# A two-layer block on one core: first-layer values laid out by head, one of four value products on GpSimd, the preparation inside the first layer's loop, double-buffered inverse corners

## The chip, the cores and the metric

One core of a Trainium2 chip (of eight) runs the whole program. The metric is the time of one execution on the device, in microseconds (us). The engines are PE (TensorE), DVE (VectorE), ACT (ScalarE), POOL (GpSimd) and SP (SyncE), which here issues all DMAs of the main path. Each engine works through its own list of instructions in order; semaphores tie the lists together.

## The reference

Input x is 4 x 1024 tokens of 128 numbers, float32 throughout. Cut to what matters:

```
xn = layernorm(x)
q, k, v = split(xn @ Wqkv.T)            # per token, 16 heads of 8
attn = softmax(q . k / 8 over the 16 heads of the same token) @ v
x = x + attn @ Wproj.T + bproj + fp4_linear(silu(fp4_linear(xn, w_gate)) * fp4_linear(xn, w_up), w_down)
xn = layernorm(x)
x = x + deltanet(xn) + moe(xn)
```

The first layer's attention is between the 16 heads of one token, so scores are 16 x 16 and values 16 x 8 for each token; it is done with products and sums on DVE, with a token in each partition. fp4_linear quantizes its input in blocks of 16 before the product. moe is a router with the best 4 of 16 experts (128 to 256 to 128, Gelu), computed densely. deltanet projects to 16 heads of 64, has a causal convolution of four taps on q, k and v, and a recurrence over the 1024 tokens of each of 4 sequences, with a state of 64 x 64 per head:

```
S = clip(a_t * S + b_t * (v_t - a_t * S k_t) k_t^T, -5, 5);  o_t = S q_t
out = (o * silu(gate)) @ Wo.T
```

The kernel computes it in chunks of 128 tokens, for which it inverts a triangular 128 x 128 matrix per head and sequence.

## The kernel before

**First layer.** The 32 tiles of 128 tokens are worked on in eight groups of four (GT = 4). The loop runs nine times: pass g does attention and feed-forward of group g, and the experts of group m = g - 1; the ninth pass has experts only. DVE's order in a pass (vector_layer0, L695 on): scores of four tiles (product L630, reduce L633), between them the router (L653 to L684, whose Exp ACT makes at L403), row maxima, hid = gated * up (L714), moments of the next group's x, quantization of hid (quantize, L244 to L255), softmax denominators, four value products (L643) with their reduces (L645), attn (L731), the first six steps of quantizing the next xn, x_new (L740), its moments, the last three steps of the quantization, xn2. In the value product v is read out of qkv with a stride, since a head's q, k and v lie side by side there (24 numbers per head). PE and ACT take up the expert work in 17 pieces, e = 0 to 16, and ACT_PIECES and PE_PIECES say behind which piece a step of the attention stands: Exp of the scores at e = 5 (L362), hid turned from e = 7 on, attn turned and the output product at e = 12, Sqrt for the second norm at e = 14. GpSimd adds up the experts (L280) in the order n = 1 to 16 and then adds the sum to X (L284). Two buffers of weighted expert outputs stand between ACT and GpSimd.

**Between the layers.** SP, ACT, DVE, PE and GpSimd wait for the last sum into X (s_moe). Then SP loads the second layer's weights, PE turns them, ACT copies them, SP stores them in HBM by chunk (w_d, wo_d); the gates of all tokens go through Exp, Ln, a running sum on PE, and back to HBM as rows (ab_d, g_d, gamma_d). When all is stored (PREP) the second layer's loop starts.

**Second layer.** The loop has 8 chunks of heads (two heads each), each with NS = 8 steps of 128 tokens: 8 filling steps, 56 main steps, 8 last ones without new keys, then draining ones. Step s works on several positions at once: keys and queries of a later chunk (kq_on), values and gate (vg_on), the inverse (solve_on), the output of the current one (out_on). The inverse of a 128 x 128 matrix is made from 32 x 32 blocks. GpSimd inverts these for four steps at once (invert_blocks, 480 pairs of L1244 and L1246 in all), in two pieces at s % 4 = 0 and 1; before it ACT copies and negates the blocks (L1458), after it ACT turns them back (L1431) and SP stores both forms (dinv_d, L1086 and L1102) and loads from them corner (L1115) and inv_t (L1118). PE then fills the rest from lower_b: half products (L1564), corner products (L1642), full products (L1689, L1726). lower_b and corner have one buffer, so SP waits for the full products (s_inv[1]) before it loads the next. A step of PE is the list in tensor_step, which begins with the half products; turning the keys (keys_turned, L1669) waits for their Silu (L1428) and stands ahead of the gate's projection (L1680). SP's list is sync_step.

## Time and profile before

| what | value |
|---|---|
| median of 3 runs | 2717.61 us (2715.39 to 2721.03) |
| the profiled execution | 2731.69 us, its span 2730.1 us |
| PE, PE weight loads | 2070.8 us (76%), 1665.5 us (61%) |
| DVE | 1840.7 us (67%) |
| ACT | 1524.6 us (56%) |
| GpSimd | 1067.1 us (39%) |
| granted TensorE clock, mean | 0.852 of full |
| DMA | 288.68 MB, 663850 packets, 106 GB/s over the span |

Busy time is the time in which an engine carries out instructions; the shares are means over stages with very different limits, so they don't say what bounds a stage. The chain of work that ended last has PE 29%, DVE 26%, issue 13%, POOL 11%, ACT 8%, DMA 7%, SPq 6%; its largest single pieces are the value product (DVE prod L643, 6%), the corner's transfer (5%) and the block inversion (POOL L1246 5%, L1244 4%).

### The profile page before, as it was taken

How to read it: one execution, taken by the hardware profiler on the slowest of the kernel's cores; microseconds unless marked ns; L12 is line 12 of the kernel's file. 1: busy time of each engine (PE TensorE's matmuls, PEld its weight loads, DVE VectorE, ACT ScalarE, POOL GpSimd, SP SyncE). 2: the span in 40 equal slices, each digit the busy share in tenths (PEclk: the TensorE clock that was granted, in tenths of full speed). 3: DMA queues.
4: the chain of work that ended last, by engine and by line, in shares of the span. 5: the costliest groups of instructions: out<-in, count | busy, mean ns of one | idle time of the engine just before them, and what ended most of it. 6: DMA issues, size and time to landing. Idle time of an engine off the chain costs nothing.

```text
span 2730.1 us, 56904 instructions
## 1 busy us (share of the span) xinstructions
PE 2070.8 (76%) x19734; PEld 1665.5 (61%) x19734; DVE 1840.7 (67%) x2822; ACT 1524.6 (56%) x3059; POOL 1067.1 (39%) x1408
## 2 busy tenths in 40 slices
PE   3387777777779445788888888888878888888786
PEld 1255555555556333677777777767667677767675
DVE  6897897897891144666767667667757667667432
ACT  2166466466465445666676566566566566566320
POOL 0033433433442205345445535535535534525510
PEclk9799899899898755798999788889888888888876
DMA  3000000000000344667676666666766776676543
GB/s 106 0 1 1 1 1 1 1 1 1 1 1 1 88 121 112 156 173 173 167 185 171 156 163 164 158 166 170 155 164 167 157 168 167 151 166 159 129 109 98
DMA packets 663850, 288.68 MB, mean 106 GB/s; under 512 B 220528, under 2 KB 648512, under 8 KB 663488
## 3 DMA queue, kind: packets, MB, share of 16 engines
q1 hardware_dynamic: 663488, 284.33, 42.6%
q8 instruction: 169, 2.77, 0.5%
q14 instruction: 193, 1.58, 0.2%
HBM read 141.66 MB, written 142.65 MB: 104 GB/s over the span
## 4 chain that ended last, share of the span: by engine, by line
PE 29%; DVE 26%; issue 13%; POOL 11%; ACT 8%; DMA 7%; SPq 6%; POOLq 1%; DVEq 0%; ACTq 0%
DVE prod L643 6%; DMA corner<-dinv_d 5%; POOL blocks_x L1246 5%; POOL block_prod L1244 4%; PE psum L1578 3%; PE psum L1528 3%; DVE attn L645 3%; PE psum L499 3%; SPq L1115 2%; PE psum L480 2%; PE psum L1575 2%; PE psum L471 2%; PE psum L1705 1%; PE psum L1604 1%; PE psum L1601 1%
## 5 line engine op out<-in xcount | busy, mean ns | idle before, releaser
L280 POOL TENSOR_TENSOR moe_sum<-moe_sum,weighted 128x512 f32<-128x512 f32 x128 | 263.5, 2058 | 486.4 <-ACT weighted L355 484.1
L499 PEld LDWEIGHTS psum<-w_all,hidden 128*128 128x128 f32 x2048 | 251.3, 194 | 76.1 <-issue 75.4
L480 PE MATMUL psum<-xn2T,w_all 128*128 128x512 f32 x512 | 264.1, 630 | 37.4 <-ACT hidden L339 37.4
L1246 POOL TENSOR_TENSOR blocks_x<-blocks_x,block_prod 128x30 f32<-128x30 f32 (+14 forms) x480 | 248.4, 518 | 44.6 <-issue 5.5
L499 PE MATMUL psum<-w_all,hidden 128*128 128x128 f32 x2048 | 252.5, 277 | 15.4 <-ACT hidden L339 15.4
L1244 POOL TENSOR_TENSOR block_prod<-blocks_l,blocks_x 128x30 f32<-128x30 f32 (+14 forms) x480 | 225.3, 469 | 36.4
L1264 POOL TENSOR_TENSOR rhs<-k_tok,neg_gamma 128x512 f32<-128x512 f32 x64 | 67.7, 1057 | 424.6 <-PE psum L1578 424.2
L339 ACT ACTIVATE hidden<-psum,b_t 128x512 f32<-128x512 f32 x256 | 172.9, 690 | 65.8 <-PE psum L480 64.9
L355 ACT ACTIVATE weighted<-psum,combine 128x128 f32<-128x128 f32 x480 | 136.5, 368 | 102.9 <-PE psum L499 102.9
L1474 ACT ACTIVATE decay<-decay,bias_s 128x128 f32<-128x128 f32 x512 | 156.5, 388 | 36.3 <-DVE bias_s L1920 36.3
L1528 PE MATMUL psum<-xn2T,w_kq 128*128 128x262 f32 x448 | 148.9, 489 | 33.9 <-DVE pmat L1963 33.9
L643 DVE TENSOR_TENSOR prod<-score,qkv 128x2048 f32<-128x2048 f32 x32 | 173.9, 5435 | 0.0
L1836 DVE SCALAR_TENSOR_TENSOR k_cols<-psum,conv_kq,k_cols 128x512 f32<-128x512 f32 x192 | 143.4, 747 | 31.6 <-ACT k_cols L1409 28.1
L1578 PE MATMUL psum<-rhs,inv_t 128*128 128x64 f32 x1024 | 164.0, 330 | 0.0
L1578 PEld LDWEIGHTS psum<-rhs,inv_t 128*128 128x128 f32 x1024 | 163.3, 250 | 0.0
L480 PEld LDWEIGHTS psum<-xn2T,w_all 128*128 128x128 f32 x512 | 94.2, 203 | 112.4 <-issue 52.5
L1256 POOL TENSOR_SCALAR_AFFINE_SELECT decay<-decay 128x1024 f32<-128x1024 f32 x64 | 69.9, 1092 | 227.6 <-DMA decay<-g_d 148.8
L1836 DVE SCALAR_TENSOR_TENSOR v_cols<-psum,conv_vg,v_cols 128x512 f32<-128x512 f32 x192 | 143.0, 745 | 23.1 <-ACT v_cols L1437 20.9
L1404 ACT ACTIVATE u_tok<-psum 128x512 f32<-128x512 f32 x64 | 38.2, 597 | 199.3 <-PE psum L1578 199.3
L1827 DVE TENSOR_REDUCE u_bound<-u_tok 128x64 f32<-128x512 f32 x64 | 43.8, 684 | 154.7 <-ACT u_tok L1404 151.6
L1836 DVE SCALAR_TENSOR_TENSOR q_cols<-psum,conv_kq,q_cols 128x512 f32<-128x512 f32 x192 | 142.9, 744 | 6.3 <-ACT q_cols L1414 4.2
L1528 PEld LDWEIGHTS psum<-xn2T,w_kq 128*128 128x128 f32 x448 | 104.2, 244 | 55.0 <-DVE pmat L1963 35.7
(261 smaller groups left out, 5122.6 us busy)
## 6 DMA issues: line engine op xcount, KB each, us to landing
decay<-g_d SPq DMA_DIRECT2D x65, 512.0 KB, 9.6
lower_d<-lower SPq DMA_DIRECT2D x64, 512.0 KB, 4.0
lower_b<-lower_d SPq DMA_DIRECT2D x64, 512.0 KB, 7.2
y_in<-y_d SPq DMA_DIRECT2D x65, 256.0 KB, 3.6
q_cols_d<-q_cols SPq DMA_DIRECT2D x64, 256.0 KB, 2.6
k_rows_d<-k_tok SPq DMA_DIRECT2D x64, 256.0 KB, 3.3
gamma<-gamma_d SPq DMA_DIRECT2D x128, 128.0 KB, 6.4
v_gate_d<-gate SPq DMA_DIRECT2D x64, 256.0 KB, 2.5
```

The costliest lines, as they stand in the source:

```text
L280: g_.tensor_tensor(moe_sum[:], moe_sum[:], weighted[:, n % 2], ALU.add).then_inc(s_acc, 1)
L339: a.activation(hidden[:, e % 3, k, :], H1_BANKS[u % 3][:, :], ACT.Gelu, bias=b1_t[:, u:u + 1]).then_inc(s_hg, 1)
L355: last = a.activation(dst[:, i, :], src[:, i * P:(i + 1) * P], ACT.Copy, scale=combine[:, m % 2, i, e:e + 1])
L480: t_.matmul(H1_BANKS[u % 3][:, :], w1_all[:, e, k * P:(k + 1) * P], xn2T[:, m * GTOK:(m + 1) * GTOK], start=True, stop=True).then_inc(s_h1, 1)
L499: last = t_.matmul(bank[:, i * P:(i + 1) * P], hidden[:, e % 3, k, i * P:(i + 1) * P], w2_all[:, e * HT + k, :], start=(k == 0), stop=(k = ...
L643: link(v.tensor_tensor(prod[:, i % 2, :].rearrange("p (h d g) -> p h d g", h=HEADS0, d=DH0), p.to_broadcast(wide), x_v.to_broadcast(wide), ...
L1244: then(g.tensor_tensor(prod, blocks_l[:, j, j + 1:BL][:, :, None].to_broadcast([P, m, j]), blocks_x[:, j, 0:j][:, None, :].to_broadcast([P ...
L1246: then(g.tensor_tensor(blocks_x[:, j + 1:BL, 0:j], blocks_x[:, j + 1:BL, 0:j], prod, ALU.subtract))
L1474: last = x.activation(decay[:, s % 2, i, :], decay[:, s % 2, i, :], ACT.Exp, bias=bias_s[:, i:i + 1])
L1528: last = t_.matmul(extended(bank_pair)[:, 2 * j:2 * j + 2, :], w, x_s[:, 2 * j:2 * j + 2, s * P - HALO:(s + 1) * P], start=True, stop=True)
L1578: last = t_.matmul(P7[:, col(HP * b + h, DH)], inv_t[:, sl, h * B + b, :], rhs[:, sl, h, b, 0, :], start=False, stop=(b == B - 1 and h == ...
L1836: v.scalar_tensor_tensor(out=dst, in0=extended(bank_pair)[:, :, k:k + P], scalar=at, in1=dst, op0=ALU.mult, op1=ALU.add).then_inc(chain if ...
```

## The change

- qkv's layout: ACT copies the turned Wqkv with the output columns permuted, so that q and k lie as 16 heads of 8 each and v lies as 8 x 16 (head innermost). Scores and values read them so.
- The value product of a group's first tile is made by GpSimd into a buffer of its own (prod_g), after the fifth expert sum (in the first group right after x_plus). DVE makes tiles 1, 2, 3 and then reduces tile 0.
- DVE's order: the first score product of the next group ahead of xn2; a second tile's scores ahead of the router's logits; the quantization of the next xn whole ahead of x_new.
- The second layer's weights are loaded, turned and stored during the first group; the gates' preparation is spread over the ninth pass; the first chunk's loads are issued ahead of the wait for s_moe.
- corner and lower_b get two buffers. SP loads both after the half products of the running step; at s % 4 = 2 the corners and inverses come after the stores of the inverted blocks, which have a semaphore each.
- Within a step: the last load of blocks moves from the end of step 3 of 4 to the next step's beginning, ACT's copy of the blocks moves behind the Silu of the keys, Silu's table is loaded ahead of the copy of u, PE's gate projection goes ahead of the turn of the keys, DVE makes the last query tap before the value taps.

The diff, cut to its core:

```
+            def value_products(g):
+                pool.wait_ge(s_prob, g + 1)
+                if g:
+                    pool.wait_ge(s_attn, g)
+                for i in range(1):
+                    g_.tensor_tensor(prod_g[:, i, :].rearrange("p (h d g) -> p h d g", h=HEADS0, d=DH0),
+                                     *value_operands(g, i), ALU.mult).then_inc(s_pv, 1)
...
                     for n in range(1, SUMS):
+                        if n == 6 and g < NG:
+                            value_products(g)
...
-            copy_weights(wqkvT[:], 0, TP[:, 0:3 * D])
+            by_head = TP[:, 0:3 * D].rearrange("p (h c) -> p h c", c=3 * DH0)
...
+            a.activation(wqkvT[:, 2 * D:3 * D].rearrange("p (d h) -> p h d", d=DH0),
+                         by_head[:, :, 2 * DH0:3 * DH0], ACT.Copy).then_inc(s_tc, 1)
...
                 if l0:
-                    scores(g, 0)
+                    if g == 0:
+                        score_products(g, 0)
+                    score_sums(0)
+                    score_products(g, 1)
+                    score_sums(1)
                 if m >= 0:
                     router_logits(m)
                 if l0:
-                    scores(g, 1)
+                    score_products(g, 2)
+                    score_sums(2)
+                if not l0:
+                    floor_gates(dve)
                 if m >= 0:
                     router_combine(m)
+                if not l0:
+                    finish_gates(dve)
...
-                    for i in range(GT):
+                    for i in (1, 2, 3, 0):
                         values(g, i)
...
-                    quantize_xn(g + 1, (0, 6))
+                    quantize_xn(g + 1, (0, 9))
...
-                    quantize_xn(g + 1, (6, 9))
+                    score_products(g + 1, 0)
...
+        lower_b = sb1("lower_b", [P, 2, NI, P])
+        corner = sb1("corner", [P, 2, NI, 2 * BL])
...
+            if z.sub_on and s % 4 == 0:
+                sp.wait_ge(s_st_low, nth(a - 1, 16))
+                waited(sp)
+                load_blocks(sp, lower_d[c, NS - 1:NS] if s == 0 else lower_d[c + 1, s - 1:s], 3)
+            if z.vg_on:
+                sp.wait_ge(s_nt, nth(b1))
+                sp.wait_ge(s_st_low, nth(m, 16))
+                waited(sp)
+                sp.dma_start(lower_b[:, z.sm % 2], lower_rows(z.cm, z.sm)).then_inc(s_ld_lower, 16)
+                if s % 4 != 2:
+                    load_corners(sp, z)
+                    load_inverses(sp, z)
...
-            if z.vg_on:
-                sp.wait_ge(s_inv[1], nth(b1))
...
+                sp.wait_ge(s_st_x, 16 * (z.group + 2))
                 waited(sp)
+                load_corners(sp, z)
...
+            if z.sub_on and s % 4 == 2:
+                sp.wait_ge(s_st_xt, 16 * (z.group + 2))
+                waited(sp)
+                load_inverses(sp, z)
...
+        def load_inverses(sp, z):
+            mine = slice((z.sm % 4) * QB * NI, (z.sm % 4 + 1) * QB * NI)
+            if z.out_on:
+                sp.wait_ge(s_u, nth(z.n))
...
+            if z.kq_on:
+                x.preload_act_table_set("silu_and_others")
...
+                    if g == 0 and e < 10:
+                        turn_weights(pe, e)
+                    if not l0 and e == 2:
+                        sum_gates(pe)
+                    if not l0 and e == 3:
+                        turn_sums(pe)
+                    if not l0 and e == 8:
+                        turn_gates(pe)
...
             value_projection(z)
+            gate_projection(z)
             keys_turned(z)
-            gate_projection(z)
```

## Rows read from the trace of the kernel before

**Rows 1.** Stages: span; then busy us (instructions) of PE, PEld, DVE, ACT, POOL; clock, DMA share, GB/s.
```profile
527.10:629.50 102.40, 77.79 (x425) 55.73 (x424) 87.61 (x79) 61.70 (x131) 40.27 (x19) 0.92 0.00 1
829.00:911.10 82.10, 74.99 (x425) 54.92 (x423) 9.66 (x31) 54.37 (x127) 30.58 (x24) 0.94 0.00 1
1116.30:2532.40 1416.10, 1184.54 (x14175) 1008.23 (x14176) 971.51 (x1887) 886.83 (x1736) 662.35 (x1084) 0.87 0.68 165
```

**Rows 2.** Single lines: count, shortest/median/longest in ns, first and last start.
```profile
L740 DVE TENSOR_TENSOR x_new<-x_plus,psum x8: 686/689/690, 122.1 to 829.1; 128x512 f32<-128x512 f32 x8
L643 DVE TENSOR_TENSOR prod<-score,qkv x32: 5175/5262/6255, 83.6 to 812.8; 128x2048 f32<-128x2048 f32 x32
L630 DVE TENSOR_TENSOR prod<-qkv x32: 2279/2283/2697, 41.2 to 766.9; 128x2048 f32<-128x2048 f32 x32
L633 DVE TENSOR_REDUCE score<-prod x32: 2285/2286/2287, 43.5 to 769.2; 128x256 f32<-128x2048 f32 x32
L280 POOL TENSOR_TENSOR moe_sum<-moe_sum,weighted x128: 1259/1272/6417, 153.2 to 908.4; 128x512 f32<-128x512 f32 x128
L1264 POOL TENSOR_TENSOR rhs<-k_tok,neg_gamma x64: 1056/1057/1060, 1084.1 to 2650.9; 128x512 f32<-128x512 f32 x64
```

**Rows 3.** Timeline, a period with DVE and GpSimd at once: start, length, instruction.
```profile
502.86 6.25 DVE L643 TENSOR_TENSOR prod<-score,qkv 128x2048 f32<-128x2048 f32 x1
...
511.34 6.41 POOL L280 TENSOR_TENSOR moe_sum<-moe_sum,weighted 128x512 f32<-128x512 f32 x1 [1.08 <-ACT weighted L355]
```

**Rows 4.** Timeline of the same period, PE and DVE; in brackets the idle time before.
```profile
485.43 0.90 PE L421 MATMUL psum<-ident,hid 128*128 128x128 f32 x3 [5.46 <-DVE hid L255]
519.71 1.12 PE L421 MATMUL psum<-ident,attn 128*128 128x128 f32 x4 [9.63 <-DVE attn L731]
...
527.13 0.69 DVE L740 TENSOR_TENSOR x_new<-x_plus,psum 128x512 f32<-128x512 f32 x1 [4.62 <-PE psum L510]
```

**Rows 5.** Timeline of the same period, ACT's Exp of scores and GpSimd's sums.
```profile
472.44 1.06 ACT L362 ACTIVATE score<-score 128x1024 f32<-128x1024 f32 x1
...
478.70 5.20 POOL L280 TENSOR_TENSOR moe_sum<-moe_sum,weighted 128x512 f32<-128x512 f32 x2 [6.23 <-ACT weighted L355]
```

**Rows 6.** Timeline at the end of the first layer and the start of the second.
```profile
909.78 1.26 POOL L284 TENSOR_TENSOR X<-X,moe_sum 128x512 f32<-128x512 f32 x1
...
970.01 0.78 ACT L1409 ACTIVATE k_cols<-psum,conv_kq 128x512 f32<-128x512 f32 x1 [33.43 <-PE psum L1526]
```

**Rows 7.** PE's waits from 1131 to 2550: for what, total us, times, longest.
```profile
PE psum L1564 <- DMA corner<-dinv_d: 79.8, 31, 5.5
PE psum L1669 <- ACT k_cols L1428: 47.3, 48, 1.1
PE psum L1715 <- DVE q_cols L1836: 40.8, 56, 4.9
...
PE psum L1564 <- issue: 12.8, 4, 4.0
```

**Rows 8.** Single main steps and one stretch of four, columns as in rows 1.
```profile
1388.80:1408.90 20.10, 18.36 (x256) 15.52 (x255) 16.81 (x33) 13.92 (x29) 4.43 (x4) 1.00 0.69 191
...
1557.70:1586.00 28.30, 25.73 (x255) 22.19 (x255) 15.61 (x31) 16.32 (x30) 16.84 (x30) 0.71 0.62 163
...
1315.00:1408.90 93.90, 81.24 (x1021) 69.02 (x1021) 69.49 (x133) 62.50 (x121) 47.46 (x78) 0.91 0.67 173
```

**Rows 9.** Timeline: one round of the block inversion, ACT and SP's issues.
```profile
1419.18 0.37 SPq L1179 DMA_DIRECT2D blocks_l<-lower_d  x1
...
1423.69 1.96 ACT L1458 ACTIVATE blocks_x<-blocks_l 128x1024 f32<-128x1024 f32 x1
...
1465.17 0.33 SPq L1086 DMA_DIRECT2D dinv_d<-blocks_x  x1
```

**Rows 10.** DMA issues from 1131 to 2550: count, KB each, median us to landing.
```profile
dinv_d<-blocks_x SPq DMA_DIRECT2D x14, 512.0 KB, 7.3
...
corner<-dinv_d SPq DMA_DIRECT2D x57, 32.0 KB, 5.3
```

More of the change, by code:

```diff
@@ new lines, in sum_gates, with turn_sums, turn_gates @@
+        def sum_gates(pe):
+            pe.wait_ge(s_const, 5)
+            pe.wait_ge(s_prep_a, 2)
+            nc.tensor.matmul(BANK_A[:, :], tri[:], log_ab[:, :, 0:H1], start=True, stop=True).then_inc(s_prep_t, 1)
+        def turn_sums(pe):
+            pe.wait_ge(s_prep_v, 3)
+            for j in range(4):
+                last = nc.tensor.transpose(BANK_B[:, col(j)], neg_g[:, j, :], ident[:])
+            last.then_inc(s_prep_t, 1)
+        def turn_gates(pe):
+            pe.wait_ge(s_prep_v, 5)
+            pe.wait_ge(s_prep_a, 5)
+            for m, bank in enumerate((BANK_A, BANK_B)):
```

291 lines of the change are left out of this document (156 added, 135 removed).

## The prediction

> **What bounds the kernel now.** I read the busy times stage by stage first [rows 1]. The run has three parts: the first layer (eight groups of four token tiles, then one pass that has only the last group's experts), a preparation between the layers, and the loop over the second layer's chunks. In a steady first-layer period of 102.4 us DVE is busy 87.6 and PE 77.8. The eight additions of x_new mark the periods; seven of them take 829.1 - 122.1 = 707.0 us [rows 2]. Next, what ends PE's idle time in such a period: PE waits 5.46 us for the quantized hidden and 9.63 us for attn, both of DVE [rows 4]. So the group is bound by DVE from the attention to attn, and between x_new and the router's Exp by PE and ACT. Then the gap: the last sum into X starts at 909.78 and the second layer's first Identity at 970.01, after 33.43 idle [rows 6].
>
> The 56 main steps of the second layer take 1416.1 us, 25.3 each, with a granted clock of 0.87 [rows 1]. What PE waits for is in the table of waits [rows 7]: corners 79.8 + issue 12.8 (SP hands the corner's transfer out late, so I count both there), the activated keys 47.3, the query taps 40.8. Single steps [rows 8] show a second price: a step without such a wait took 20.1 us at clock 1.00, the one after a 2.80 us corner wait 28.3 us at 0.71, so part of it ran at the 1.2 GHz level instead of 2.4; PE's busy time for the same 255 matmuls went from 18.4 to 25.7. Four steps are one cycle of the block inversion: 1416.1 / 14 = 101.2 on average, 93.9 in the stretch of four that I show.
>
> **The change, part by part.** The sum is made against the profiled execution, 2731.7 us (span 2730.1), which is 14.1 us or 0.5% above the median 2717.6; I take the gain over unchanged.
>
> *Value product, new order of v.* Before, each value product reads v with 96 bytes from element to element and takes 5.26 us; the score product, as long and with contiguous runs, takes 2.28; a reduce of the scores 2.29 [rows 2]. After, v is stored head by head inside, the rows of the weight copy being permuted once. No trace shows this product with contiguous v: bounds 2.28 to 5.26. I take 2.28, since output, count and type are those of L630. Per group 4 x 5.26 = 21.0 us of products become 3 x 2.28 = 6.8: 14.2 off DVE; the four reduces stay. The Trainium skill (SBUF — State Buffer, "Door 1: The DMA port swizzle", the note on cachelines) says that an access pattern pays when each access enters a new 16-byte line; the row agrees in sign. Without that rule the sum would keep 5.26 for three tiles, the fourth rival below.
>
> *GpSimd's product.* Its duration is bounded by four times a 512-element GpSimd product with a broadcast operand, 4 x 1.06 = 4.2, and four times the sum L280, 4 x 1.27 = 5.1 [rows 2]; I take 4.6. It isn't free: a value product on DVE that started with GpSimd at work took 6.25 instead of 5.26, and a GpSimd sum that met one took 6.41 instead of 1.27 [rows 3]. Whichever has begun keeps the other out to its end. So I charge DVE with the whole 4.6 us. The Trainium skill (SBUF — State Buffer, "SBUF: two separate sides") states just this, an exclusive lock of a shared port pair for the whole instruction, and speaks against this edit: 2.28 us of DVE are bought with up to 4.6. Its page GPSIMD Engine Reference, "Elementwise — side-by-side cycle accounting", gives 4.497 us for a 2048-element tensor_tensor; by it the charge would be 4.5.
> When does it run? It waits for the Exp of the scores (472.44 to 473.50, 48.8 us after x_new at 424.7) and stands behind the fifth expert's sum, at 478.70 [rows 5]. The Exp sits in ACT's order at e = 5 and doesn't move. By then DVE, 4.6 us ahead (next item), has nearly finished quantizing hid, so the stall falls after hid, on xn and the first value product. Behind the product on POOL is the sixth sum; ACT's eighth weighting waits for it, over 10 us later, free.
>
> *Order on DVE.* The last three steps of quantizing xn move ahead of x_new (2.1 us into a 4.62 us wait [rows 4]); the first score product moves into the wait for std2; a second tile's scores go ahead of the router's logits. The router's Exp stays where PE and ACT put it, but DVE then has one tile of scores (4.57 us) less to do behind it.
> *New period, by position after x_new.* DVE: hid at 60.7 - 4.6 = 56.1; attn at 94.9 - 4.6 - 14.2 + 4.6 = 80.7. PE: it came to the turn of attn at 85.4 and waited; with the hid wait down by 4.6 it comes at 80.8. The two meet. From the turn to x_new it took 7.4 [rows 4], so the period is 80.8 + 7.4 = 88.2, less 1 to 2 us because PE ran slowly after both waits: 87 (85 to 91). Late next is PE, no longer DVE. Five steady periods at 87, first and last at 86 and 84: 605 instead of 707.0, -102. The first group has no expert work and is DVE's: -14.2 + 4.6, -10.
>
> *Preparation into the loop.* The weights' turns run in the first group, where PE, ACT and SP have nothing of the experts to do: free; they delay the Exp there by six copies out of PSUM, under a quantization of hid that DVE does meanwhile; if that cover is gone, by some 4 us. The gates' part goes into the last expert pass, which is PE's: 75.0 busy of 82.1 [rows 1]. It adds 13 matmuls and transposes, Exp and Ln ahead of the experts, and one change of ACT's table and back with three passes between: by estimate 3, 3 and 2 us of PE's time: +8 (5 to 12). Its 24 stores are issued some 15 to 20 us before the end. DVE's long reciprocal lies beside PE. The gap goes: from 911.1 to 970.0 [rows 1, 6], less 1 for GpSimd's memsets: -58. If the cover failed, that is, if the last stores landed late, up to 20 of it would come back.
>
> *Main loop.* Corners and lower_b get a second buffer and are issued after the half products, a step ahead: waits of 92.6 us go in three of four steps. The gate projection now fills the wait for the activated keys (47.3), the query taps no longer queue behind the value taps (40.8), Silu's table is loaded under the wait for u. SP now waits early in a step for half products and u; behind it stand the stores of y and gamma's loads, which aren't due for 5 us more. What is late next is the inversion. The copy of the blocks ended at 1425.65, 16.7 us into its step, and the store of the result was issued at 1465.17, 39.5 later: GpSimd without a pause [rows 9]. The copy moves ahead but must await its load, whose issue, at 1419.18, was 10.3 us into the step [rows 8, 9]; with 2 to 3 us to land it can end at 14.7. Then 14.7 + 39.5 = 54.2, store landed +7.3, corners +5.3 [rows 10]: the fourth step starts at 67 after the first. Steps of 24 (ACT stands still for the copy's load), 20 and 20 would start it at 64, so PE still waits 3 us once in four, and the fourth step takes about 23, partly at the lower clock: 90 per four steps instead of 101.2: 14 x 11.2 = -157. The last seven steps: -5. Filling steps: 0, they are paced by a chain through DVE and ACT.
>
> **Sum:** -102 - 10 + 8 - 58 - 157 - 5 = -324. 2717.6 - 324 = 2393.6 us.
>
> **Rivals.**
> 1. The inversion ring holds the loop: ACT's wait in the first step, the stores and the late corners leave 97 per four steps. For it: the ring's 67 us is above three fast steps, and after each wait the clock falls. Against: 93.9 was reached with the old waits in place [rows 8]. Main loop -59: 2492.
> 2. Every step reaches the fast step, 20.1 to 21, 84 in four: -241 instead of -157: 2310. For it: PE's own work is 18.4. Against: the 67.
> 3. GpSimd gets the port while DVE still quantizes hid: hid 4.6 late, PE's wait returns, period 92: +35, 2429. It needs the fifth sum 3 us earlier than I place it.
> 4. The value product stays at 5.26 (the stride wasn't its cause): attn 9 us later, period 96, +63 +9: 2466.
> 5. Slower than before: SP's in-order queue. Its new waits stand ahead of the y store, gamma and, a step later, the lower store, on which the block load, the copy and the whole ring depend. If each turn through them adds up, the loop, not the first layer, decides: outside it 324 - 157 = 167 is gained, so the kernel is slower once a main step is above 25.3 + 3.0 = 28.3 us, every step what a step after a bad wait is today; at 29.5 it gives 2785. Against: DMA and SP kept up with 20.1 us steps.
> The change not doing what it says would be the preparation still outside: 20 us at most, inside the range.
>
> **Chances.** Forecast (2340 to 2450) 0.50; rival 1 0.18; rival 2 0.15; rival 3 0.06; rival 4 0.06; rival 5 0.03; nothing measurable 0.02. The range for 8 in 10 goes from rival 2's side to rival 1's: 2305 to 2490. A measurement tells about 0.2% from no change; faster 0.95, same 0.02, slower 0.03.
>
> **What would show it.** Right: attn product near 2.3 us on DVE; additions of x_new 85 to 91 apart; PE's wait for attn near nothing; under 3 us between the last X sum and the second layer's first Identity; corner waits about once in four steps; clock in the main loop at 0.92 or more. Wrong: a GpSimd product above 5.1 us or a hid wait above 5; corner waits in every step, PE waiting on ACT's block copies, or longer landings at a DMA share above 0.85.

## The result, and the profile after

| | before | after |
|---|---|---|
| median of 4 runs each | 2719.32 us (2715.39 to 2722.94) | 2552.88 us (2545.18 to 2555.94) |
| ratio | | 0.9384, 95% interval 0.9357 to 0.9410 |
| span of the profiled execution | 2730.1 us | 2549.1 us |
| granted clock, mean | 0.852 | 0.884 |

The kernel became 166 us faster, where 324 was forecast: the sign was right, the time missed the range on the slow side by 63 us. The two profiled spans differ by 181.0 us; the one before lay above its median, so the differences of stages below carry some 10 us of uncertainty.

The stages of after, bounded by the same events as before. Columns as in [rows 1]: up to the first x_new; the seven periods to the last; the last expert pass with the second layer's filling; the 56 main steps; the rest.

```profile
0.00:111.46 111.46, 45.48 (x149) 28.29 (x150) 81.28 (x76) 28.75 (x52) 9.66 (x13) 0.86 0.52 134
111.46:716.63 605.17, 523.40 (x2877) 380.29 (x2876) 541.09 (x529) 417.94 (x888) 242.34 (x134) 0.97 0.00 1
716.63:949.29 232.66, 151.63 (x938) 114.25 (x937) 98.99 (x190) 140.60 (x291) 77.24 (x103) 0.77 0.32 75
949.29:2364.27 1414.98, 1136.76 (x14176) 984.02 (x14175) 963.87 (x1888) 876.80 (x1738) 662.73 (x1084) 0.88 0.67 165
2364.27:2549.10 184.83, 135.61 (x1599) 117.28 (x1598) 76.39 (x134) 46.40 (x91) 52.23 (x83) 0.79 0.45 119
```

| part | before | after | difference | forecast |
|---|---|---|---|---|
| start to the first x_new | 122.1 | 111.5 | -10.6 | -10 |
| seven periods | 707.0 | 605.2 | -101.8 | -102 |
| last expert pass, to the end of the last X sum | 81.9 | 86.7 | +4.7 | +8 |
| gap up to the second layer's first Identity | 59.0 | 1.3 | -57.7 | -58 |
| filling steps | 146.3 | 144.7 | -1.7 | 0 |
| 56 main steps | 1416.1 | 1415.0 | -1.1 | -157 |
| last seven steps | 134.0 | 120.9 | -13.0 | -5 |
| the rest | 63.7 | 63.9 | +0.2 | 0 |

One row carries the whole miss. Outside the main loop the forecast's own terms come to -167, and -179.9 was measured. In the loop, 157 us were forecast and 1 came. That 1 is a balance of two changes: TensorE's busy time fell from 1184.5 us [rows 1] to 1136.8, since less of it ran at the lower clock, and its idle time rose by 47. What TensorE waits for in the loop (line, for what: total us, times, longest), to be read against [rows 7]:

```profile
PE psum L1821 <- ACT full_prod L1548: 107.0, 32, 14.4
PE psum L1784 <- DVE inv_t L2104: 68.4, 56, 1.5
PE psum L1659 <- DMA corner<-dinv_d: 34.7, 13, 4.6
PE psum L1670 <- ACT w_cols L1564: 28.0, 24, 1.5
PE psum L1659 <- issue: 22.5, 6, 5.2
```

The waits for activated keys and for query taps are gone, and those for corners fell from 31 times to 13. In their place stand the full product, and each step's own chain of corner products (1.2 us in each of 56 steps); 28 us for the w columns come on top. In the kernel before, the lines that answer to the first two had small sums:

```profile
PE psum L1726 <- ACT full_prod L1462: 27.7, 14, 2.0
...
PE psum L1689 <- DVE inv_t L1999: 7.9, 19, 0.7
```

The full product's eviction is late because ACT itself stands still, once in each round of the inversion (four steps); 101 of PE's 107.0 us fall in that step:

```profile
ACT blocks_x L1517 <- DMA blocks_l<-lower_d: 107.3, 14, 14.1
```

The mean lengths of the four steps of a round, from one start of the half products to the next:

| s % 4 | 0 | 1 | 2 | 3 | four |
|---|---|---|---|---|---|
| before | 27.7 | 22.4 | 27.1 | 23.9 | 101.1 |
| forecast | 24 | 20 | 23, the wait for corners in it | 23 | 90 |
| after | 32.5 | 19.9 | 24.8 | 23.9 | 101.1 |

Step 0 alone is 8.5 us above the forecast. One round, whose step 0 starts at 1649.19, shows what happens in it (start, length, instruction; in brackets the idle time before):

```profile
1657.96 0.41 SPq L1137 DMA_DIRECT2D decay<-g_d  x1
1658.99 0.37 SPq L1259 DMA_DIRECT2D blocks_l<-lower_d  x1
1659.70 2.53 SPq L1155 DMA_DIRECT2D lower_b<-lower_d  x1
1662.42 5.57 SPq L1244 DMA_DIRECT2D corner<-dinv_d  x2
...
1668.19 1.94 ACT L1517 ACTIVATE blocks_x<-blocks_l 128x1024 f32<-128x1024 f32 x1 [8.60 <-DMA blocks_l<-lower_d]
...
1673.62 1.94 PE L1821 MATMUL psum<-inv_t,full_prod 64*64 64x64 f32 x16 [8.84 <-ACT full_prod L1548]
1675.49 2.08 PE L1832 MATMUL psum<-q_cols,k_cols 64*128 64x128 f32 x16
...
1710.61 3.20 SPq L1162 DMA_DIRECT2D dinv_d<-blocks_x  x1
...
1722.53 1.20 SPq L1244 DMA_DIRECT2D corner<-dinv_d  x2
```

SP issues the 128 KB load of the blocks at 1658.99, and ACT gets it only at 1668.19, 9.2 us later. For 8.60 us ACT stands still, and behind its copy stand the evictions of values, square, gate, keys and of the full product, for which PE waits 8.84 us, and then runs three lines at nearly twice their duration (L1832 takes 1.16 us one step earlier, 2.08 here). The landings in the loop (count, KB, median us from issue to landing):

```profile
decay<-g_d SPq DMA_DIRECT2D x56, 512.0 KB, 9.8
lower_b<-lower_d SPq DMA_DIRECT2D x56, 512.0 KB, 10.8
dinv_d<-blocks_x SPq DMA_DIRECT2D x14, 512.0 KB, 10.9
blocks_l<-lower_d SPq DMA_DIRECT2D x14, 128.0 KB, 9.3
corner<-dinv_d SPq DMA_DIRECT2D x56, 32.0 KB, 7.6
```

The kernel before had [rows 10] for the inverses' store and the corner, and for the others:

```profile
decay<-g_d SPq DMA_DIRECT2D x56, 512.0 KB, 9.6
lower_b<-lower_d SPq DMA_DIRECT2D x56, 512.0 KB, 7.5
...
blocks_l<-lower_d SPq DMA_DIRECT2D x14, 128.0 KB, 2.8
```

The forecast added up a ring: from the blocks' copy over the inversion, its store and the corners to the start of the round's fourth step (s % 4 = 3). Its parts in both kernels, means of 14 rounds in us:

| part of the ring | forecast | before | after |
|---|---|---|---|
| the copy of the blocks ends, from the start of step 0 | 14.7 | 19.5 | 21.6 |
| GpSimd's inversion, up to the issue of its store | 39.5 | 41.3 | 40.6 |
| the store lands | 7.3 | 6.7 | 10.2 |
| up to the corners' issue | 0 | 5.2 | 0.3 |
| up to the start of the fourth step | 5.3 | 4.6 | 4.5 |
| sum | 66.8 | 77.3 | 77.2 |

So the ring was as long before as after. The change did take out the 5.2 us between store and corners, and gave them back at the copy and at the store's landing. The corner loads of this step land in some 4 us in after; the 7.6 above is the median of all steps.

### The profile page after: what moved, and what is told of

The parts are those of the page before. It is cut to its first block, busy times and chain, and to the rows that moved or that the text cites. A ratio compares the mean times of both kernels' runs of the same rounds, so it can differ in the third digit from the quotient of the medians.

```text
span 2549.1 us, 57042 instructions
## 1 busy us (share of the span) xinstructions
PE 1992.9 (78%) x19734; PEld 1624.1 (64%) x19734; DVE 1761.6 (69%) x2816; ACT 1510.5 (59%) x3058; POOL 1044.2 (41%) x1417
## 4 chain that ended last, share of the span: by engine, by line
PE 21%; SPq 16%; DVE 16%; issue 14%; DMA 13%; POOL 11%; ACT 7%; POOLq 1%; ACTq 0%; DVEq 0%
DMA blocks_l<-lower_d 5%; DMA dinv_d<-blocks_x 5%; POOL blocks_x L1326 5%; PE psum L543 4%; POOL block_prod L1324 4%; SPq L1244 4%; PE psum L524 4%; SPq L1253 2%; DMA lower_d<-lower 2%; DVE attn L700 2%; SPq L1213 2%; PE psum L515 2%; DVE prod L698 2%; PE psum L1623 2%; PE psum L1800 1%
## 5 line engine op out<-in xcount | busy, mean ns | idle before, releaser
L306 POOL TENSOR_TENSOR moe_sum<-moe_sum,weighted 128x512 f32<-128x512 f32 x128 | 199.1, 1555 | 417.4 <-ACT weighted L389 414.5
L543 PEld LDWEIGHTS psum<-w_all,hidden 128*128 128x128 f32 x2048 | 260.3, 200 | 74.4 <-issue 72.8
L524 PE MATMUL psum<-xn2T,w_all 128*128 128x512 f32 x512 | 250.2, 600 | 41.5 <-ACT hidden L373 41.5
L543 PE MATMUL psum<-w_all,hidden 128*128 128x128 f32 x2048 | 262.5, 284 | 15.4 <-ACT hidden L373 15.4
L1326 POOL TENSOR_TENSOR blocks_x<-blocks_x,block_prod 128x30 f32<-128x30 f32 (+14 forms) x480 | 248.4, 518 | 37.6
L1821 PE MATMUL psum<-inv_t,full_prod 64*64 64x64 f32 x1024 | 86.8, 246 | 127.8 <-ACT full_prod L1548 119.5
L1821 PEld LDWEIGHTS psum<-inv_t,full_prod 64*64 64x64 f32 x1024 | 78.2, 159 | 136.9 <-SPq L1078 95.4
L524 PEld LDWEIGHTS psum<-xn2T,w_all 128*128 128x128 f32 x512 | 88.6, 192 | 110.5 <-ACT hidden L373 54.7
L1673 PE MATMUL psum<-rhs,inv_t 128*128 128x64 f32 x1024 | 154.4, 317 | 0.0
L1673 PEld LDWEIGHTS psum<-rhs,inv_t 128*128 128x128 f32 x1024 | 153.5, 237 | 0.0
L1336 POOL TENSOR_SCALAR_AFFINE_SELECT decay<-decay 128x1024 f32<-128x1024 f32 x64 | 69.8, 1091 | 177.5 <-DMA decay<-g_d 141.1
L1784 PE MATMUL psum<-corner,lower_b 64*64 64x64 f32 x1024 | 72.1, 221 | 75.1 <-DVE inv_t L2104 75.1
```

The lines of the kernel that those rows point to most:

```text
L306: g_.tensor_tensor(moe_sum[:], moe_sum[:], weighted[:, n % 2], ALU.add).then_inc(s_acc, 1)
L524: t_.matmul(H1_BANKS[u % 3][:, :], w1_all[:, e, k * P:(k + 1) * P], xn2T[:, m * GTOK:(m + 1) * GTOK], start=True, stop=True).then_inc(s_h1, 1)
L543: last = t_.matmul(bank[:, i * P:(i + 1) * P], hidden[:, e % 3, k, i * P:(i + 1) * P], w2_all[:, e * HT + k, :], start=(k == 0), stop=(k = ...
L1326: then(g.tensor_tensor(blocks_x[:, j + 1:BL, 0:j], blocks_x[:, j + 1:BL, 0:j], prod, ALU.subtract))
L1673: last = t_.matmul(P7[:, col(HP * b + h, DH)], inv_t[:, sl, h * B + b, :], rhs[:, sl, h, b, 0, :], start=False, stop=(b == B - 1 and h == ...
L1821: last = t_.matmul(PC[0:2 * BL, 1, col(i, 2 * BL)], full_prod[low, i, :], inv_t[low, nx, i, low], start=True, stop=True)
```

## The experiments

Each ran beside the kernel before on one chip, but not all on the same chip (e1 to e4 and e9 to e11 on one, e5 to e8 on a second, e12 on a third), so times of different groups are compared by the ratio to before. "The loop" is the 56 main steps of the one profiled execution. Kernels with the same code in it differ by 9 us (before 1416.1 and e4 1424.9; after 1415.0, e7 1411.6, e5 1405.6), in one pair by 22 (e9 and e10), so a difference under some 20 us in the loop alone tells little.

**First question: is it the blocks' load?**

*e1_blocks_first.* SP issues the last load of blocks ahead of the decay's:

```
+            if z.sub_on and s % 4 == 0:
+                ... load_blocks(sp, lower_d[...], 3)
             if z.kq_on:
                 ... load_decay(sp, c + 1 + (s + 1) // NS, (s + 1) % NS)
-            if z.sub_on and s % 4 == 0:
-                ... load_blocks(sp, lower_d[...], 3)
```

> One edit in the changed kernel: at s % 4 = 0 SP issues the last load of blocks ahead of the decay load, not behind it. Theory A (the load queues behind the 512 KB of decay, lands after 9.3 us instead of the 2.8 of before, and ACT stands still for it, 107 us in the main loop): landing back to 3 to 4 us, ACT's wait below 40 us, the 56 main steps fall from 1415 us to about 1330, the kernel to about 2465. Rival B (the early loads of corners and lower_b have filled the queues, whatever the order): landing stays near 9 us, the time within 10 us of 2553. Rival C (the place of the copy in ACT's order is what costs): the wait shrinks but the main steps stay above 1390.

*e2_copy_late.* ACT's copy of the blocks goes back to its old place, behind the Silu of the queries (L1544), SP as in after.

> One edit in the changed kernel: ACT's copy of the blocks goes back behind the Silu of the queries. Theory A: ACT arrives some 5 us later at the copy, so most of its standing still goes (below 30 us), but the copy ends no earlier than before and the inversion starts as late: the main steps fall by 20 to 60 us. Rival C: main steps near 1330. If the inversion ring alone sets the loop: within 10 us of 2553.

*e3_both.* Both edits.

> Both edits together. Theory A: no better than the load ahead alone, perhaps 10 to 20 us worse since the inversion starts later. Rival C: better than either, main steps below 1310.

| | time, us | ratio to before [95%] | loop | 128 KB load lands | four steps |
|---|---|---|---|---|---|
| after | 2552.9 | 0.9384 [0.9357, 0.9410] | 1415.0 | 9.3 | 32.5, 19.9, 24.8, 23.9 |
| e1 | 2509.5 | 0.9241 [0.9195, 0.9288] | 1381.6 | 2.7 | 26.8, 21.2, 27.8, 22.9 |
| e2 | 2520.4 | 0.9299 [0.9275, 0.9324] | 1384.7 | 9.3 | 32.0, 20.0, 25.6, 21.2 |
| e3 | 2504.9 | 0.9254 [0.9226, 0.9283] | 1375.0 | 2.6 | 26.8, 21.5, 27.4, 22.6 |

Exchanging two issues of SP brings the landing from 9.3 back to 2.7 us, though both transfers are as large as before. So the load waits behind the 512 KB broadcast of the decay, issued 1 us ahead of it in after. The Trainium skill (DMA: Bandwidth & Descriptors, "Two DMAs through the same engine are not ordered") says that within one queue of an engine descriptors start in order but overlap; the two landings agree with that. The copy now ends 16.7 us into its step instead of 21.6, step 0 is 5.7 us shorter, and the loop 33 us; theory A had 85, and the forecast's ring would have given 155. Step 2 became 3 us longer: ACT now waits there for GpSimd, six times (29.3 us for the turned copy L1520 in e1; 39.1, seven times, in e3), and PE behind it for the full product. In e2, where the late load has less behind it on ACT, the loop gains about as much, though ACT's waits for the load fell only from 107.3 to 77.9 us and not below the 30 that theory A expected. The two edits together gain no more than the first alone that the intervals could tell. So the load was a cause, and a second one stands close behind it.

*e4_old_loop.* First layer, preparation and filling of after, but the main loop with one buffer of lower_b and corner and all orders of before (SP, ACT, PE, DVE).

> The changed kernel with the second layer's steps as before the change (one buffer of corner and lower_b used, loads behind the full products, old order on SP, ACT, PE and DVE); the first layer and the preparation as changed. If the two parts are separate, as the traces say: 56 main steps of 1416 us, last ones of 134, the kernel 2551 to 2570, so that the loop's edits are worth the 13 us of the last steps at most. If the changed loop has a gain of its own that something else ate: clearly slower, 2600 or more.

2566.2 us, ratio 0.9471 [0.9428, 0.9514]; loop 1424.9, the last seven steps 130.9. The waits of before are back: corners 75 us in sum, query taps 53, activated keys 49. So all that the change does to the second layer's loop is worth 20 us (1555.8 against 1535.9 for the 56 and the seven steps; 24 by the two ratios, whose intervals are apart), somewhat more than the 13 expected, and the first layer and the preparation carry the rest.

**Second question: what holds the loop once the blocks are in time?**

*e6_half_ring*, on top of e1: 15 of the 30 pairs of the inversion are left out, so the inverses are not the true ones.

```
-        SUB_SPLIT = (range(1, 16), range(16, BL - 1), ())
+        SUB_SPLIT = (range(1, 16, 2), range(17, BL - 1, 2), ())
```

> The changed kernel with the last load of blocks ahead of the decay load, and with half of the pairs of the block inversion left out (15 of 30, so the inverses and all that is computed from them are not the reference's): GpSimd's inversion takes about 20 us in place of 39. It asks what holds the main loop once the blocks come in time (56 steps in 1381.6 us, four steps in 98.7). Ring (the way from the blocks' copy over the inversion to the corners holds the loop, and the low clock of TensorE only follows its waits): waits for GpSimd and for the corners go, 56 steps of 19.8 us plus 24 us at the loop's turns, 1135 to 1180 us, and of the 18 steps whose 16 inv_t products take 3.51 us instead of 1.90 few are left. Clock (a third of the steps runs at the lower clock whatever the waits): waits go, but the 18 slow steps stay, each some 4 us longer: 1210 to 1260 us. Queue (the long issues and landings of SP's transfers hold the loop, not the inversion): above 1330 us, with waits for corners still there.

2468.6 us, ratio 0.9132 [0.9095, 0.9170]; loop 1344.2. With GpSimd's 20 us gone from the ring the loop lost 37 us, and no more: its steps are 24.9, 22.1, 24.5, 24.5. PE's wait for corners didn't fall, it rose from 37.6 to 55.3 us, and nearly all of it (54) stands ahead of the fourth step, whose corners come after the store of the inverses. One such step, from 1459.07; GpSimd's last product had ended at 1456.46:

```profile
1467.45 0.70 SPq L1137 DMA_DIRECT2D decay<-g_d  x1
1468.34 0.50 SPq L1155 DMA_DIRECT2D lower_b<-lower_d  x1
1469.11 4.99 SPq L1162 DMA_DIRECT2D dinv_d<-blocks_x  x1
...
1482.62 1.20 SPq L1244 DMA_DIRECT2D corner<-dinv_d  x2
...
1485.69 1.06 PE L1659 MATMUL psum<-corner,lower_b 32*32 32x32 f32 x32 [6.23 <-DMA corner<-dinv_d]
```

The inverses are ready before the step begins, yet SP comes to their store only 10 us into it, right behind 1 MB of decay and lower_b; the store lands after 11.9 us in the median (10.9 in after, 5.8 in e1), and only then can the corners be issued. In the other steps of a round the corners' own issue is held up behind the same 1 MB: in the step before this one it kept SP for 6.57 us. That is what the queue theory expected, but the transfer that pays most is the store.

*e8_back_late*, on top of e1: ACT's turned copy back (L1520) stands behind the full product's eviction, and SP loads the corners ahead of the store that waits for that copy.

> The changed kernel with the last load of blocks ahead of the decay load, and ScalarE's turned copy of the inverses moved behind the eviction of the full product, the corners' loads ahead of that copy's store on SP. Ring in order (ScalarE waits for GpSimd in a place where the value tokens, the square, the gate and the full product's eviction stand behind it): the waits of TensorE for the full product (49.9 us) and for SP's queue (26 us) fall by half or more, the loop goes from 1381.6 to about 1345 us and the kernel from 2509.5 to about 2475 us. Ring in length (the inversion itself ends too late for the corners): the same time as before, the wait only turns up at the corners: 2505 to 2515 us.

2523.5 us, ratio 0.9318 [0.9267, 0.9370]; loop 1399.6. ACT's wait for GpSimd fell from 29.3 to 5.6 us, but PE waits 75.9 us for corners instead of 37.6, and ACT 46.1 for blocks instead of 41.0. The order theory (1345 us in the loop) is out. The length theory had it right that the wait would only turn up at the corners; its 2505 to 2515 us were passed by 8, with a ratio whose interval overlaps that of e1.

*e9_corners_first.* SP's head of a step in the order blocks, corners, lower_b, inverses, decay:

```
             if z.vg_on:
                 ... waits for s_nt, s_st_low
+                if s % 4 != 2:
+                    load_corners(sp, z)
                 sp.dma_start(lower_b[:, z.sm % 2], ...)
                 if s % 4 != 2:
-                    load_corners(sp, z)
                     load_inverses(sp, z)
+            if z.kq_on:
+                ... load_decay(...)
```

> The changed kernel with SP's order at the head of a step turned round: blocks, corners, lower_b, inverses, and the decay load last (it was decay, blocks, lower_b, corners, inverses). Nothing is left out. Queue (the small loads land 8 to 10 us late because 1 MB of decay and lower_b is issued just ahead of them, and a step can't be shorter than that): the 32 KB corner lands in 3 to 4 us instead of 7 to 9, SP's corner issue shrinks from 5 to 6 us to about 1.3, the waits for corners fall from 37.6 us to under 15, and the main loop goes from 1381.6 us (blocks first alone) to 1330 to 1350 us; the kernel 2465 to 2480 us. Ring (the inversion's length holds the loop once the blocks come in time): waits move to the next link, loop 1375 to 1385 us, kernel 2505 us. Rival (decay now lands too late for the mask and the Exp): waits for decay appear on GpSimd and ScalarE, loop above 1390 us.

*e11_corners_half.* The same, with the half inversion of e6.

> The same order of SP's loads as in the run beside it, and half of the pairs of the block inversion left out (what is computed from the inverses is not the reference's). With blocks first alone, the half inversion took the loop from 1381.6 to 1344.2 us, and left 55.3 us of waits for corners. Queue: those waits go too, the loop falls to 1285 to 1310 us, which is the forecast's own figure (90 per four steps, 1260) plus what the lower clock takes. Ring: with the order mended as well the loop is the same as the run beside it less 37 us. Clock: about a third of the steps keep 16 inv_t products of 3.51 us instead of 1.90, whatever is waited for.

| | time, us | ratio [95%] | loop | 32 KB corner lands | PE's wait for corners |
|---|---|---|---|---|---|
| e1 | 2509.5 | 0.9241 [0.9195, 0.9288] | 1381.6 | 9.5 | 37.6 |
| e9 | 2490.0 | 0.9190 [0.9158, 0.9223] | 1359.7 | 2.4 | none listed |
| e6 | 2468.6 | 0.9132 [0.9095, 0.9170] | 1344.2 | 9.3 | 55.3 |
| e11 | 2425.3 | 0.8949 [0.8917, 0.8982] | 1312.5 | not shown | 8.6 |

The landings in e9:

```profile
lower_b<-lower_d SPq DMA_DIRECT2D x56, 512.0 KB, 4.9
decay<-g_d SPq DMA_DIRECT2D x56, 512.0 KB, 9.2
dinv_d<-blocks_x SPq DMA_DIRECT2D x14, 512.0 KB, 2.8
corner<-dinv_d SPq DMA_DIRECT2D x56, 32.0 KB, 2.4
```

The corner lands in 2.4 us, lower_b in 4.9 instead of 10.6, and the decay, now last, takes no longer than it did first. The longest issue of a corner fell from 5.3 to 1.7 us. The transfers behind the decay pay for it: against e1, gamma lands in 7.5 us instead of 4.4, the gate's store in 6.6 instead of 4.5, the queries' in 7.1 instead of 4.5, and GpSimd's waits for the decay rise from 77.5 to 126.9 us. With the half inversion the new order is worth 32 us in the loop, and the kernels' intervals are far apart (e6, e11). With the full one it is 22, less than the 30 to 50 expected, and the intervals of e1 and e9 overlap, so there the gain is likely and not certain. Half of the inversion is worth 37 us in the old order and 47 in the new one: each hides a part of the other. e11's 1312.5 lies just above the queue theory's 1285 to 1310 and below the ring's 1322. One bunch is left in it: at s % 4 = 2 the store of the inverses still goes behind lower_b and decay, and lands in 10.2 us; an order with that store ahead wasn't run.

In e9 ACT waits for GpSimd as long as in e1 (29.9 us, six times), and step 2 is again the longest, 27.5. The traces show why, and it isn't the inversion's length alone. A round starts at every fourth step, the loop turns at every eighth, and at its first step GpSimd's list has the check of the state's clip (check_clip: a flag is made, loaded and branched on) between the step's own work and the inversion. A round of e9 that starts at 1322.4:

```profile
1335.58 2.01 ACT L1518 ACTIVATE blocks_x<-blocks_l 128x1024 f32<-128x1024 f32 x1
```
```profile
1336.99 0.18 POOL L1366 TENSOR_TENSOR flag<-within,no 1x1 int32<-1x1 int32 x1
1348.19 0.15 POOL L1321 MEMSET blocks_x<- 128x32 f32 x1 [11.02 <-issue]
```

The blocks are ready at 1337.6, and GpSimd takes them up 10.6 us later, having stood for 11.02 us without a wait that the profile shows. In the seven rounds with the check this delay is 6 to 11 us in e9 and in e1 (in after 1.0 to 2.8, hidden behind the late load), in the seven others 0.15 us. All of ACT's six waits for GpSimd fall in rounds with the check, and so does all that the half inversion gains: from e9 to e11 the rounds with the check go from 96.9 to 89.3 us, the others from 97.3 to 98.2. So the second cause, close behind the load, is that GpSimd starts late once in eight steps. What takes the time after the check isn't shown, and no run has the check in another place.

**Third question: the lower clock.** Even e11 is 52 us above the forecast's 1260. The 16 inv_t products of a step take 1.90 us at the upper clock and 3.51 at the lower. They took over 3 us in 22 of 56 steps before, and in 19 of after, 18 of e1, 10 of e2, 22 of e6, 21 of e9, 18 of e11 and 19 of e10. The count tells of one place in the step only: e2 has half as many as e1, and the same mean clock in its loop (0.89).

*e10_corners_dve* is e9 with all value products on VectorE (below). On top of it, *e12_busier_pe* makes each step's gate projection twice into the same bank, 1.02 us more of work in front of the wait for the second corner product:

```
+                t_.matmul(P6[:, :], w_vg[:, 1, :], x_s[:, :, col(z.sm)], start=True, stop=True)
                 t_.matmul(P6[:, :], w_vg[:, 1, :], x_s[:, :, col(z.sm)], start=True, stop=True).then_inc(s_pg, 1)
```

> The version with SP's order turned and all value products on VectorE (2464.3 us, main loop 1338.1 us, 20 steps whose 16 inv_t products take 3.51 us and not 1.90), and the gate projection of each step made twice into the same bank: 1.02 us more of TensorE's work in every step, in front of the wait of 1.2 to 1.5 us for the second corner product, and no change in the result. It asks where the lower clock comes from, for which the forecast had no term. Idle (the clock falls after waits, and short waits in each step are enough): the wait before the second corner product shrinks to about 0.4 us, steps with slow products fall from 20 to under 14, the loop is no longer than 1338 us though 57 us of work are added, and may be 20 us shorter. Load (the lower clock comes in a fixed share of the time, or of busy time, whatever stands idle): 20 slow steps stay and the loop is 10 to 40 us longer.

2458.7 us, ratio 0.9085 [0.9053, 0.9117], against 2464.3 and 0.9107 [0.9075, 0.9139]: no difference that can be told, with 57 us of matmuls added at the durations of the upper clock. The loops of the two, e10 first (columns as in [rows 1]):

```profile
935.12:2273.18 1338.06, 1121.66 (x14177) 968.69 (x14176) 970.88 (x1888) 877.64 (x1737) 663.87 (x1084) 0.90 0.71 174
```
```profile
932.39:2262.62 1330.23, 1146.90 (x14289) 971.59 (x14288) 973.72 (x1888) 877.06 (x1739) 664.04 (x1084) 0.92 0.71 175
```

The work went into the wait it was meant for (the wait before the second corner product fell from 61.7 to 21.1 us), the clock in the loop rose from 0.90 to 0.92, and TensorE's busy time by 25 us instead of 57. The steps with inv_t products over 3 us fell from 19 to 13; counted with those near 2.8 us, as the expectation's 20 was, to 15, where fewer than 14 were expected. Over the whole program the clock was 0.903 to 0.906 in the four runs of e12 and 0.894 to 0.897 in those of e10. All that is on the idle side: small idle times in every step have a part in the lower clock. It isn't shown what makes the rest.

**Fourth question: the first layer's two edits.**

*e5_all_dve.* VectorE makes all four value products of a group.

```
                 if i == 0:
-                    dve.wait_ge(s_pv, g + 1)
-                    made = prod_g
+                    (tile 0 is made like the others)
```

> The changed kernel with VectorE making the value product of a group's first tile too, none on GpSimd. Main theory (VectorE is what a first-layer period waits for, and GpSimd's product saves it one of four at 2.3 to 2.4 us, less what the shared port takes): seven periods of x_new last 605.2 plus 7 x 2.4, about 622 us, the kernel 2570 us. Rival (the product on GpSimd locks VectorE out for its 4.5 to 5.9 us, so that nothing is saved or it costs): 605 us or less, kernel 2553 or faster, down to 2535 us. Rival (TensorE sets the period there): within 3 us of 605 either way.

2529.7 us, ratio 0.9349 [0.9301, 0.9396]; seven periods 599.1 us against after's 605.2. By time the two can't be told apart (the intervals overlap), which is enough against the main theory's 2570: GpSimd's product saves nothing. The seven periods of the nine other profiled kernels with the contiguous v and GpSimd's product took 603.8 to 610.8 us, those of the three without it (e5, e10, e12) 593.5 to 599.1. The trace of after shows why:

```profile
517.76 4.97 POOL L291 TENSOR_TENSOR prod_g<-score,qkv 128x2048 f32<-128x2048 f32 x1
```
```profile
520.11 4.77 DVE L698 TENSOR_TENSOR prod<-score,qkv 128x2048 f32<-128x2048 f32 x1
...
527.23 2.34 DVE L698 TENSOR_TENSOR prod<-score,qkv 128x2048 f32<-128x2048 f32 x1
```

VectorE's first value product, started while GpSimd's ran, ended 2.2 us after it and took 4.77 us instead of 2.34, as if it had made no headway until GpSimd had finished. Against 2.3 us saved, 2.4 are lost here. GpSimd's 5.43 us (median of 8) are also above the forecast's upper bound of 5.1.

The comparison that settles it is e10 against e9, run side by side:

> A version meant to be the fastest: SP's order of the run e9, and all four value products of a group on VectorE, none on GpSimd. Nothing is left out. From the changed kernel with all products on VectorE (2529.7 us, seven periods 599 us against 605) and the order: queue theory 2445 to 2465 us; if the order brings nothing beyond the blocks' place, 2490 to 2500 us.

e10 took 2464.3 us, ratio 0.9107 [0.9075, 0.9139], e9 0.9190 [0.9158, 0.9223]: without GpSimd's product the kernel is faster, by 0.9% and with intervals apart. Of it the periods give 13 us (593.5 against 606.7), 1.9 each, more than the 0.1 by which the loss above exceeds the saving; the two loops, which are the same code, differ by 22 in these two executions. Neither surplus is explained.

*e7_v_strided.* Both value products read v with a stride of 8 numbers again; the values meet other scores than in the reference. (The expectation says 16; the edit gives 8, 32 bytes.)

```
-x_v = qkv[...].rearrange("p (d g) -> p d g", d=DH0)
+x_v = qkv[...].rearrange("p (g d) -> p d g", d=DH0)
```

> The changed kernel with the values read in the order (head, column) by both value products, so that the innermost operand strides by 16 elements as in the kernel before; the values meet the wrong scores, so the output is not the reference's. Main theory (the contiguous operand is what makes the value product 2.4 us and not 5.26): VectorE's three products go back to about 5.2 us, GpSimd's to 5 us or more, a period is longer by 3 x 2.8 = 8.5 us less what VectorE idled, seven periods 605 -> 650 to 665 us, the kernel 2600 to 2610 us. Rival (the short product comes from elsewhere, such as its place beside other work): products stay at 2.4 us, and nothing moves. Rival (TensorE takes over as the bound at 86 us): products lengthen but the periods only by 2 to 3 us each, the kernel 2570 us.

2600.1 us, ratio 0.9606 [0.9564, 0.9648]; seven periods 655.8 us. VectorE's products:

```profile
L698 DVE TENSOR_TENSOR prod<-score,qkv x24: 3828/4479/8774, 88.0 to 756.0; 128x2048 f32<-128x2048 f32 x24
```

against, in after,

```profile
L698 DVE TENSOR_TENSOR prod<-score,qkv x24: 2229/2418/6183, 87.2 to 703.1; 128x2048 f32<-128x2048 f32 x24
```

So the stride is the cause: 4.48 us at 32 bytes from element to element, 5.26 at 96 [rows 2], 2.42 contiguous (medians). The Trainium skill (SBUF — State Buffer, "Door 1: The DMA port swizzle") says that each access that enters a new 16-byte line pays; e7 agrees in that a stride of 32 bytes, too, enters a new line with each access and pays, though less than one of 96 (2.1 us more than contiguous, against 2.8). The periods follow the products, 7.2 us each, and PE's waits for attn rise from 9.7 to 52.9 us: in after VectorE and TensorE are about level in the period.

## Why the prediction was half right

*The first layer.* Forecast 605 us for seven periods, measured 605.2; the first group -10.6 against -10. This closeness is partly luck: the value product took 2.42 us (2.28 assumed), GpSimd's 5.43 (4.6), and the additions of x_new came 82 to 89 us apart around the 87 of the forecast. PE's wait for attn is nearly gone, as forecast (9.7 us in seven periods, 69.8 before). That PE alone bounds the period now isn't shown: PE is busy for 523.4 and VectorE for 541.1 of 605.2 us, and e7's longer products on VectorE went into the period nearly whole. The charge of the GpSimd product on VectorE was the right treatment, and it should have led one step further: 2.3 saved for 4.6 charged is a loss. e10 confirms the loss; e5 only that nothing is saved. The fourth rival (the stride isn't the cause) fell with e7; the third (GpSimd in the way of hid) didn't come.

*Preparation.* -57.7 for the gap against -58, +4.7 for the last pass against +8. Its cover held in both places.

*The main loop, the step that failed.* The forecast put "2 to 3 us to land" for a load whose place it had just read as moved, and took the store's landing from [rows 10] unchanged. SP's new order (decay, blocks, lower_b, corners, inverses) stands in the kernel; the forecast costed SP's waits in it, but not what the transfers do to each other. Before, the last load of blocks landed in 2.8 us and the store of the inverses in 7.3; behind 512 KB and 1 MB they took 9.3 and 10.9 (medians). The term of the copy, 14.7 us, measured 21.6, the term of the store, 7.3, measured 10.2 in the mean, and these two make nearly all of the ring's 77.2 against 66.8. The corner's 5.3 held (4.5). With the late copy step 0 took 32.5 us instead of 24, since ACT stands still with the full product's eviction behind it. The gain of 92.6 us of corner waits, and of 88 of keys and taps, went to the full product (107 us, before 28), the wait for corners that stayed (34.7 + 22.5) and the second corner product (68.4, before 7.9).

A check would have warned. The same sum for the kernel before, 16.7 + 39.5 + 7.3 + 5.3, gives 68.8 us, and its fourth step starts 77.2 after the first. The 16.7 was one round's; the mean of 14 is 19.5, and 5.2 us between store and corners weren't in the sum. One thing came as forecast: PE waits for corners once in four steps, 34.4 us in 12 of 14 rounds, 2.5 each where 3 was put.

The signs were named: "PE waiting on ACT's block copies, or longer landings", but the latter only "at a DMA share above 0.85". The share was 0.67, and 0.68 before. It was the wrong gauge: the mean share stayed the same while the load's landing went from 2.8 to 9.3 us.

*What else was missing.* With both exchanges (e9) the loop is 1359.7, still 100 above the 1260 forecast. Of it 47 us go with half of the inversion, all in the rounds with the check of the clip: the forecast had "GpSimd without a pause", read from a round that starts at 1408.9 and has no check, and left out that GpSimd starts late in every second round. Of the other 52, 35 us are PE's waits marked "issue" at the loop's turns, every eighth step (12.8 before, 22.5 in after, 34.6 in e11); the forecast had dropped the 12.8 with the corners, and what makes them isn't shown. The rest would be the clock: 0.92 or more was forecast, 0.88 granted (0.91 in e11), because the forecast took a step's length at the upper level for three steps of four. A step at clock 1.00 had 18.36 us busy [rows 8]; 56 of them are 1028, and after had 1136.8. So the lower clock costs TensorE some 109 us of busy time, an estimate from these numbers; how much of it is time of the loop isn't shown.

*The rivals.* The first, "the inversion ring holds the loop", came nearest by mechanism (ACT's wait in the first step, the stores and the late corners), and had 97 per four steps; 101 were measured. The fifth, SP's queue, was half of it: not SP's waits but the order of its transfers. The slow end of the range, 2490, was about that first rival's number with no addition for the landings; since the range rested on durations from another order of issue, it was too narrow.

## What to carry to other kernels

When a change moves a transfer, its landing time doesn't move with it: look at what is issued just ahead of it on its queue, and put small loads on the critical path before large ones that have a step of slack. Here two exchanges of issues, with no byte less, were worth some 33 and 22 us of a loop that double buffering, reordering and preloading together had moved by 1. A second buffer takes a wait away only where data were waiting for room; if they then arrive in a bunch, the wait returns in another place. Before a ring of times is used to forecast, let it give the kernel before, in its mean and not in one round. Before work is shared out to GpSimd, hold its whole duration against what VectorE saves. The fastest versions with nothing left out are e10 and e12, 2464.3 and 2458.7 us, 0.911 and 0.909 of before, where the change as made has 0.938.

## What the runs showed of the hardware

- A 128 KB load took 9.3 us to land when issued 1 us behind a 512 KB broadcast load on the same queue, and 2.7 us when issued ahead of it; a 32 KB load 9.5 behind 1 MB (e1), and 2.4 ahead (e9). The decay's load paid nothing for going last (9.4 and 9.2 us); what is issued behind it did (gamma 4.4 and 7.5).
- A 512 KB store landed in 2.8 us in the median of e9 and in 11.9 of e6, where it was issued right behind 1 MB of loads.
- Issuing can itself be held up: the pair of corner loads kept SP for 5.57 us behind such loads in the round shown of after, and for 1.2 us where nothing large was just ahead (at 1722.53 there). All that SP issues afterwards is late by the same.
- A GpSimd product of 2048 elements per partition took 5.43 us in the median, 6.83 with the strided operand, and a VectorE product that began under one ended 2.2 us after it.
- After a flag was made, loaded and branched on, GpSimd stood for 11.02 us before its next instruction, with nothing that it waited for.
- Work added to TensorE in front of a short wait in each step (57 us in all, by its duration at the upper clock) left the kernel's time where it was, with a clock of 0.92 instead of 0.90 in the loop.
